# Reading the projection's banks in the fourth unit of a group instead of the fifth, in an AdaLN block on one Trainium2 core

## The diff under test

`read_heads`, the statistics, the reciprocal root and the two small operations behind them are issued in the unit with `cb == 3` instead of `cb == 4`, on VectorE and GpSimd; ScalarE's normalization of those rows moves from `cb == 5` to `cb == 4`. No instruction is added or removed, and no wait is changed. TensorE's and SyncE's lists stay as they are. The last group is read behind the loop, as before.

```diff
@@ -925,7 +925,7 @@
                     copy_odd_values(u + 1)
                 if cb == 1 and g + 1 < NG:
                     ln_apply(xa, xa, rs1, sh1, rstd1_done, 2 * (g + 2), xn_done)
-                if cb == 5 and g:
+                if cb == 4 and g:
                     ln_apply(xn2, xr, rs2, sh2, rstd2_done, 2 * g, h2n_done)
                 carry_sums(u)
 
@@ -1196,7 +1196,7 @@
                     turns(u + 1)
                 for m in ANGLE_AT.get(u, ()):
                     table_angle(m)
-                if cb == 4 and g:
+                if cb == 3 and g:
                     read_heads(g - 1)
                 position_products(u)
                 assoc_products(u)
```

## The program it belongs to

```python
sa, ca, ga, sb, cb, gb = (mod[:, 0], mod[:, 1], mod[:, 2], mod[:, 3], mod[:, 4], mod[:, 5])
h = _layernorm(x, axis=-1) * (1 + ca) + sa
# _L0_attn_ref(h):
k = jnp.exp(1j * ((h @ Wk).reshape(B, T, 16, 64) * 10.0))
v = (h @ Wv).reshape(B, T, 16, 64)
rotors = jnp.exp(1j * (t[:, None, None] * freqs))[None]
out_pos = jnp.real(jnp.cumsum(v * rotors, axis=1) * jnp.conj(rotors)) / sqrt(t + 1)
out_assoc = jnp.real(jnp.cumsum(v * jnp.conj(k_shifted), axis=1) * k) / sqrt(t + 1)
out = (out_pos * g_pos + out_assoc * g_assoc).reshape(B, T, 1024) @ Wo
x = x + ga * out
h = _layernorm(x, axis=-1) * (1 + cb) + sb
x = x + gb * _L0_ffn_ref(h, ...)          # top-2 of 16 experts
```

## The kernel as it stood

| | |
|---|---|
| median of 3 runs | 892.63 us (890.92 to 893.62) |
| the profiled execution's own time | 892.16 us, span 890.4 us, mean granted TensorE clock 0.905 |
| PE (TensorE matmul) | 703.5 us busy, 79% |
| DVE (VectorE) | 637.7 us busy, 72% |
| POOL (GpSimd) | 598.1 us busy, 67% |
| ACT (ScalarE) | 409.5 us busy, 46% |

### Profiler output for the unedited kernel

The page is one execution under the profiler, slowest core; times in us unless marked ns, Lnnn a source line. Parts: engine busy times, 40 slices in busy tenths (PEclk is TensorE's granted clock), DMA queues, the critical chain, the costliest instruction groups (busy, mean ns, idle before and its releaser), DMA issues.

```text
span 890.4 us, 11769 instructions
## 1 busy us (share of the span) xinstructions
PE 703.5 (79%) x2530; PEld 429.0 (48%) x2531; DVE 637.7 (72%) x1220; ACT 409.5 (46%) x1025; POOL 598.1 (67%) x668
## 2 busy tenths in 40 slices
PE   3898799889878898798997770249999999999800
PEld 2354365446454565464554560126665656556500
DVE  3599979999999999999999859952222222222368
ACT  3695544658545666466663310513333333333342
POOL 6676757868878779688786810445777777778600
PEclk9998999999999899999998875559999999999955
DMA  5534326648447566473464639321222222223287
GB/s 145 187 74 92 72 47 170 138 96 229 96 101 213 110 171 144 97 187 74 122 139 95 165 123 350 118 82 61 85 86 88 82 84 84 80 82 88 67 316 261
DMA packets 67613, 113.54 MB, mean 128 GB/s; under 512 B 8880, under 2 KB 46768, under 8 KB 67568
## 3 DMA queue, kind: packets, MB, share of 16 engines
q0 software_dynamic: 16656, 53.75, 26.8%
q1 hardware_dynamic: 48800, 59.27, 19.7%
q10 hardware_dynamic: 2112, 0.01, 0.1%
HBM read 48.66 MB, written 31.33 MB: 90 GB/s over the span
## 4 chain that ended last, share of the span: by engine, by line
PE 40%; DVE 19%; POOL 17%; issue 11%; DMA 10%; ACT 1%; DVEq 1%; SPq 0%; POOLq 0%; ACTq 0%
PE ps L707 16%; PE ps L723 7%; DMA position_heads<-egu 7%; POOL position_heads L1444 5%; POOL egu L1436 4%; PE ps L522 4%; PE ps L595 4%; POOL head_parts L1458 4%; PE ps L604 3%; DVE egu L1096 2%; PE ps L699 2%; PE ps L715 2%; DVE trig L1318 2%; POOL position_heads L1452 2%; DVE ps L1105 2%
## 5 line engine op out<-in xcount | busy, mean ns | idle before, releaser
L1444 POOL TENSOR_TENSOR position_heads<-egu,rotor_tables 128x1024 f32<-128x1024 f32 x64 | 139.6, 2182 | 46.7 <-DVE egu L1096 41.8
L522 PE MATMUL ps<-attention_weights,head_parts 128*128 128x256 f32 x512 | 134.4, 410 | 33.4 <-DVE xr_and_h L1049 27.8
L595 PE MATMUL ps<-egu,attention_weights 128*128 128x512 f32 x256 | 132.0, 640 | 35.5 <-DVE turns L1056 34.2
L707 PE MATMUL ps<-egu,xgT 128*128 x316 | 152.5, 605 | 2.6 <-issue 1.2
L1365 DVE TENSOR_TENSOR head_parts<-head_parts,ps 128x256 f32<-128x256 f32 x79 | 33.3, 421 | 145.3 <-ACT head_parts L951 145.3
L522 PEld LDWEIGHTS ps<-attention_weights,head_parts 128*128 128x128 f32 x512 | 100.7, 205 | 50.2 <-DVE xr_and_h L1049 30.0
L604 PE MATMUL ps<-egu,attention_weights 128*128 128x512 f32 x256 | 124.6, 611 | 0.0
L1458 POOL TENSOR_TENSOR head_parts<-position_heads 128x512 f32<-128x512 f32 x63 | 96.1, 1526 | 20.2 <-DMA position_heads<-egu 20.2
L1436 POOL TENSOR_TENSOR egu<-egu,rotor_tables 128x512 f32<-128x512 f32 x64 | 77.3, 1207 | 30.8 <-ACT egu L805 27.9
L1552 POOL DMA_INDIRECT y_scratch<-xr_and_h,row_indices x79 | 79.2, 1002 | 25.4 <-issue 20.2
L951 ACT ACTIVATE head_parts<-ps 128x256 f32<-128x256 f32 x79 | 30.3, 383 | 143.0 <-PE ps L707 143.0
(11 more groups left out here) (199 smaller groups left out, 1303.6 us busy)
## 6 DMA issues: line engine op xcount, KB each, us to landing
position_heads<-egu POOLq DMA_DIRECT2D x63, 512.0 KB, 4.6
y_scratch<-xgT SPq DMA_DIRECT2D x8, 1024.0 KB, 6.7
egu<-y_scratch SPq DMA_DIRECT2D x16, 512.0 KB, 7.8
xa<-in_L_attn_x_dram SPq DMA_DIRECT2D x8, 512.0 KB, 3.9
xr_and_h<-in_L_attn_x_dram SPq DMA_DIRECT2D x8, 512.0 KB, 4.4
x_scratch<-xr_and_h SPq DMA_DIRECT2D x8, 512.0 KB, 4.2
egu<-in_L_ffn_gate_w_dram SPq DMA_DIRECT2D x16, 256.0 KB, 7.7
egu<-in_L_ffn_up_w_dram SPq DMA_DIRECT2D x16, 256.0 KB, 7.6
```

The lines of the kernel that those rows point to most:

```text
L522: last = nc.tensor.matmul(ps[:, WO + q // 2, (q % 2) * D:(q % 2 + 1) * D], mixed[:, u % 4, q * P:(q + 1) * P], wo[:, cb, :], start=(cb == ...
L595: last = nc.tensor.matmul(ps[:, U, :], wk[:, k, cb * P:(cb + 1) * P], hT[:, g % 2, k, :], start=(k == 0), stop=(k == KT - 1))
L707: last = nc.tensor.matmul(ps[:, 2 + (s - 1) % 2, :], xgT[:, k, (s - 1) % 4, :], egu_v[:, ds(e, 1), k, :], start=(k == 0), stop=(k == KT - 1))
L1444: gp.tensor_tensor(heads_p[:, s, :, :].rearrange("p r (par i) -> p r par i", par=2), sums_p[:, s, :, :].unsqueeze(2).to_broadcast([P, 2, 2 ...
```

## Forecast, written ahead of the run

The prediction took VectorE to bound the unit loop; new waits of 4 + 4 x 0.9 + 2 x 2.1 = 11.8 us, with 0 to 3 us for the moved transfers outside that sum, led to 904.5 us, range 899.5 to 910.

## On the chip

Slower: a run takes 0.67% more time than it did.

The changed kernel takes 898.19 us (median of 11 runs, 896.59 to 903.19) where the kernel before takes 892.63 us in the same comparison (11 runs, 887.51 to 896.61). The ratio is 1.0067, with a 95% interval of 1.0046 to 1.0088, so it is slower by 4.1 to 7.9 us. The prediction was 904.5 us with a range from 899.5: the right way, but twice the size.

The account below looks back on a forecast made before the run.

Parts of the forecast that it names:

- That VectorE bounds the loop: In the 64 units, VectorE is busy with hardly a gap outside the first groups, about 6.3 to 6.4 us a unit.
- the wait of TensorE which the change removes: Fifth unit of a group: TensorE idles 4.71 us for VectorE; removing it, some 25 us over the groups, gains nothing.
- The size of the new waits: VectorE waiting for the last projection's banks at the fourth unit's end: 4 + 4 x 0.9 + 2 x 2.1 = 11.8 us.
- 4 us of it in the first: First late group: VectorE free at 120.0, banks full at 128.1; of these 8.1 us some 4 us are lost.
- The moved burst of transfers: Rows' store and transfers behind the normalized rows move up a unit, nearer the next rows' load: 0 to 3 us.
- a case for the other side: Banks full in time, GpSimd catches up, six 1 us waits for odd products go: about 888 us; faster by over 0.3%: 0.04.

## Afterwards

### Why the prediction was right in direction and twice too large

**The main cause.** The change makes the kernel slower because VectorE, which paces the unit loop (64 units of work, 8 to a group of rows), comes to the two PSUM banks of the output projection before TensorE has filled them: in the changed kernel it waits for them 15.6 us in seven groups (8.11, 2 x 2.02, 0.99 and 3 x 0.82 us), where it waited for them in none of these groups before. With the reading moved 2 us down VectorE's list in the same unit, behind three products that need nothing of it, these waits shrank to 5.0 us and the time fell from 898.19 to 887.75 us, below the 892.6 us of the kernel before. So the unit isn't too early; only the place in front of the products is.

**That VectorE bounds the loop, and that the wait of TensorE which the change removes is worth nothing: right.** TensorE's 27.8 us of waits ahead of the next group's first projection went away, and its waits for VectorE's turns (the keys' rounded angles) grew from 34.2 to 65.2 us. It waits for VectorE at another line.

**The size of the new waits: right.** The forecast was 11.8 us net for the seven groups, 4 us of it in the first. Measured are 15.6 us of waits, less 3.5 us ahead of the turns and 1.0 us for the copied values that the first group had anyway: 11.1 us. With that group alone left in its old units the kernel took 896.09 us, 2.1 us less by the medians. By the profile it was 2.8 us: the 8.1 us less the waits of 3.5, 1.0 and 0.8 us that came in its place. Both are somewhat less than the 4 us of the forecast.

**The moved burst of transfers: this step failed.** Behind the normalized rows SyncE issues a burst of transfers (the next rows, zeros, the normalized rows; 2 MB in the group read), and the change moves it. The prediction put this at a loss of 0 to 3 us, and its sum counted nothing for it. What went away with it are VectorE's waits for GpSimd's odd products, ahead of its position sums: 6.4 us, 5.7 us of them behind the bursts. The prediction named the right waits, six of about 1 us, but only as a case for the other side, and it gave VectorE's new waits as the reason for their going, since GpSimd catches up in them. When that idle time was taken away, with the reading moved down behind the products, all but one (0.63 us) of these waits stayed away, so that idle time isn't needed.

What the burst does to them is shown in the kernel before. There it starts 0.8 us ahead of a transfer of GpSimd that adds one kind of heads to the other (512 KB). That transfer took 9.2 us, where the median is 4.6 us; GpSimd stood 2.5 to 2.8 us for it in each of six groups, and VectorE about 1 us behind it. With the burst held back by one event in the kernel before, except in the last group, and nothing else changed, the waits ahead of the position sums went from 6.4 to 0.7 us, and the time to 0.9945 (0.9925 to 0.9965) of it, 5 us less. So in the kernel before the start of the burst alone is worth 5 us.

That it is only the order of two issues, ahead or behind, is not shown. With the burst held back the next transfer of heads was slow as well, and GpSimd still stood 14.3 us in all for such transfers (20.2 us before); but it stood a unit later, ahead of products that VectorE needs only after its longest unit, and nobody waited. In the changed kernel the transfer of the same unit as before was slow again (8.4 us in the group read), but GpSimd asked for it later, stood 0 to 1.9 us for it, and VectorE didn't wait. These two accounts are read from the traces, and what share of the 6.4 us the moved burst has in the changed kernel, beside GpSimd's own work on these rows that moved too, was not measured. The Trainium skill, page "DMA: Bandwidth & Descriptors", section "Issuing engines are not separate DMA queues", says that transfers started by different engines run on the same 16 DMA engines and interleave. The 9.2 us of a transfer beside the burst, issued by another engine, agrees.

**A cost that the prediction lacked.** TensorE's idle time moved from before the projection to before the keys, where it is 5.4 to 5.9 us long. Behind one of 5.4 us the granted clock was 0.55 over 6.5 us, mostly the lower level of 1.2 GHz, and keys took 3.78 us instead of 1.88 us. In four of the seven groups the values behind them were slow too (2.6 to 3.2 us), ScalarE's copy of them came late, and VectorE waited 0.6 to 1.1 us for it, 3.7 us in sum. In the whole stretch its waits for that copy grew from 1.5 to 5.6 us; the other 1.9 us stand elsewhere in the groups, and what causes them is open. The Trainium skill, page "TensorE: Matmul & The Clock Gate", section "What's actually happening", says that a gate lets fewer clock pulses through when the engine has been little busy; the rows agree. This cost was read from the traces and not isolated by a run; it is not all of the growth, as the kernel before with its burst held back in every group has 3.7 us of these waits too.

**The sum.** From the twelfth unit to the last reading VectorE's waits went from 19.3 to 26.8 us: +15.6 for the banks, -0.5 at the last reading, +4.1 for the copied values, -2.7 ahead of the turns, -6.4 ahead of the position sums, -2.6 at the end. The 2.7 us are the 3.5 us that became part of the first group's wait for the banks, less a new wait of 0.9 us. What took the 2.6 us at the end of the loop away was not tried. The sum is +7.5 us, and the stretch grew by 7.6 us in the profiled executions; the measured ratio of 1.0067 (1.0046 to 1.0088) is 4.1 to 7.9 us. Had the 6.4 us stayed, the same sum would be 13.9 us, an estimate: the costs that the prediction lacked were smaller than the gain that it had taken for a loss.

### What to carry to other kernels

Before work is moved forward on the pacing engine, compare the time at which its input is complete with the time at which the engine would ask for it, and put the independent work of the same unit in front of it: here 2 us of products in front of the reading turned a loss of 5.6 us into a gain of 4.8 us. A step that triggers a burst of transfers moves other engines' transfers too, so look in the trace for the transfer that it slows, and for how much room the engine that waits for that one has at that moment. Check the last turn of a loop by itself: holding the burst back took away 5.7 us of waits in the loop and added 6.8 us at the last reading, until the last group was left out.

### What the hardware showed that was not expected

A 512 KB accumulating transfer takes 4.6 us in the median and took 9.2 us when it was issued 0.8 us behind the first transfer of a burst from another engine. Issued 0.8 us ahead of the burst it was down within 6.3 us (issued at 382.15 us, used without a wait at 388.44 us). Issued 3.3 us into the burst it took 8.7 us, and 4.8 us into it 8.4 us. So moving the burst by 3 us changed which transfer it slowed and hardly how much. The kernel gained 5 us by it, by the traces because the engine that waits for the transfer had more room a unit later. In the kernel before all six bursts that were 0.8 us ahead of a heads transfer were followed by a wait of VectorE of 0.7 to 1.0 us; in the changed kernel, where all seven bursts are behind one, there is no such wait.
